# Making the attention operands during the first chunk, spreading the first scores by TensorE, and adding x2's share in every chunk

## The diff under test

- **Sizes.** `ACT_STEPS` 10 to 9 (stages 1 to 7) and `ACT_FIRST` 9 to 10 (stage 0 from chunk 1 on), so DVE has 7 steps a chunk in the later stages and 6 in stage 0. Products are made per group of 8 row tiles with all heads (`GROUP`), still eight of them of the same 128x1056 size: group 0, both signs, then group 1, and so on, in the order in which chunks of stage 0 use them (two chunks per group).
- **Opening.** ACT and DVE share the copies of the transposed x. Four new matmuls give s of stage 0 already spread over the partitions, from a copy of W a_src in all columns. DVE's reduction over x2 moves behind its copies. The weights' transposes move ahead of the s rows on PE, and their copy ahead of all comparisons on ACT. Then ACT compares, exponentiates, compares, copies the s rows (two copies instead of eight), rounds group 0, stores the rows and compares the rest of chunk 0. x2's halves are made after that.
- **Products** are made by DVE instead of POOL, groups 1 to 3 in its chunks 0 to 3 of stage 0.
- **PE** has no pass over x2 of its own: all matmuls with the mask are 260 wide, also in stage 0, and the first attention matmul waits for x2's halves and group 0. Its two loops are written out.
- POOL's loads of chunk 1 and 2 of adj come behind the s rows, instead of behind the products; x and x2 load their quarters in the order 0, 2, 1, 3.

```diff
-ACT_STEPS = 10
-ACT_FIRST = 9
+GROUP = 8
+ACT_STEPS = 9
+ACT_FIRST = 10
+X2_FROM = 0
...
@@ gpsimd
-            pool.wait_ge(vz_scaled, 1)
-            pool.wait_ge(pe_pro, 3 * NC)
-            for j in range(2 * H):
-                wait(pool, second_ready, j + 1 - PARTS)
-                operand(pool, j)
...
+            pool.wait_ge(s_row_sums, 2)
             load_chunk(1)
             load_chunk(2)
...
@@ tensor
+            for h in range(H):
+                last = pe.matmul(ps[:, h, :], w_src_all[:, h, :], xT[:, 0:CH], start=True, stop=True)
+            last.then_inc(s_first_sums, 1)
...
             pe.wait_ge(gin_w_landed, 16 * (2 * L + 6))
...
+            last.then_inc(wt_turned, 1)
+            pe.wait_ge(xw_ready, NC)
+            pe.wait_ge(ds_ready, NC)
+            for half in range(2):
+                if half == 1:
+                    pe.wait_ge(wt_ready, 1)
+                for g in range(half * 4, half * 4 + 4):
+                    last = pe.matmul(ps[0:H, g, :], wext[:, F + H:F + 2 * H], xT[:, g * CH:(g + 1) * CH],
+                                     start=True, stop=True)
+                last.then_inc(s_row_sums, 1)
+            pe.wait_ge(s_row_ready, 2)
...
-            wait_apart(pe, [(x2_second, 1)])
-            for t in range(K):
-                wait_apart(pe, [(turned, t + 1)])
-                for c in range(NC):
-                    for k in range(K):
-                        add_x2(0, t, c, k, c == 0 and k == 0, c == NC - 1 and k == K - 1)
-            pe.wait_ge(second_ready, 2 * H)
...
+                    if first and c % 2 == 0:
+                        pe.wait_ge(second_ready, c + 2)
+                    if first and c == X2_FROM:
+                        pe.wait_ge(x2_second, 1)
...
-                            width = H * G if first else H * G + F
+                            width = H * G if first and c < X2_FROM else H * G + F
...
-            attention_chunks(pe, attend)
+            for n in range(NC):
+                attend(n, n % 2)
...
-            with pe.Fori(0, (NC - 4) // 2) as i:
-                gather(i * 2 + 4, 0, gin_masks[0], (mask_landed[0], i * 16 + 16), layers(i * 2 + 3), 2)
-                gather(i * 2 + 5, 1, gin_masks[1], (mask_landed[1], i * 16 + 16), layers(i * 2 + 4), 2)
+            for p in range(4, NC):
+                gather(p, p % 2, gin_masks[p % 2], (mask_landed[p % 2], (p // 2 - 1) * 16), layers(p - 1), 2)
...
@@ scalar
+            act.wait_ge(wt_turned, 1)
             act.activation(wt[:].rearrange("p l n -> p (l n)"),
...
+            def compare_first():
+
+                act.wait_ge(dbig_ready, 1)
+                act.wait_ge(s_first, 1)
+                for k, h in steps[0:4]:
+                    greater(0, 0, 0, k, h)
+                act.wait_ge(exp_ready, 1)
+                act.activation(vz[:, 0], ds[:, :, 0:H], ACT.Exp).then_inc(vz_ready, 1)
+                act.activation(vz[:, 1], ds[:, :, 0:H], ACT.Exp, scale=SLOPE).then_inc(vz_ready, 1)
+                act.wait_ge(exp_ready, 3)
+                act.activation(uw[:, 0], uw[:, 0], ACT.Exp).then_inc(uw_ready, 1)
+                act.activation(uw[:, 1], uw[:, 1], ACT.Exp, scale=-1.0).then_inc(uw_ready, 1)
+                for k, h in steps[4:10]:
+                    greater(0, 0, 0, k, h)
+                for half in range(2):
+                    act.wait_ge(s_row_sums, half + 1)
+                    act.activation(s_rows[:, half * 4 * CH:(half + 1) * 4 * CH],
+                                   ps[0:H, half * 4:(half + 1) * 4, :].rearrange("p b n -> p (b n)"),
+                                   ACT.Copy).then_inc(s_row_ready, 1)
+                    first_parts(half)
+                act.wait_ge(s_row_ready, 2)
+                act.dma_start(s_dram, s_rows).then_inc(s_stored, 16)
+                for k, h in steps[10:]:
+                    last = greater(0, 0, 0, k, h)
+                last.then_inc(act_steps, 1)
+                for c in range(1, NC):
+                    if c == 1:
+                        act.wait_ge(x2_scale, 1)
+                        act.wait_ge(s_stored, 16)
+                        act.activation(x2part[:, 0], x2raw, ACT.Copy, scale=x2top[:, 2:3]).then_inc(x2_first, 1)
+                    if c == 2:
+                        act.wait_ge(x2_second, 1)
+                    if 2 <= c < 5:
+                        first_parts(2 * c - 2)
+                        first_parts(2 * c - 1)
+                    wait(act, b_used, c + (1 - RING))
+                    for k, h in steps[:act_count(0, c)]:
+                        last = greater(0, 0, c, k, h)
+                    last.then_inc(act_steps, 1)
...
@@ vector
+            def product(j):
+
+                q = j % 2
+                if j >= PARTS:
+                    dve.wait_ge(second_ready, j + 1 - PARTS)
+                dve.tensor_copy(part[j % PARTS][:, :, FH], vz_den[:, q, operand_tiles(j), :].rearrange(
+                    "p t h -> p (t h)")).then_inc(den_cols, 1)
+                dve.tensor_tensor(part[j % PARTS][:, :, 0:FH],
+                                  xw[:, operand_tiles(j), :].rearrange("p t (h f) -> p (t h) f", h=H),
+                                  vz[:, q, operand_tiles(j), :].rearrange("p t h -> p (t h)").unsqueeze(2)
+                                  .to_broadcast([P, GROUP * H, FH]), ALU.mult).then_inc(part_ready, 1)
...
+            def open_stage():
+
+                for j in range(2):
+                    product(j)
+                for t in range(K):
+                    turn(0, 0, t)
+                for j in range(2):
+                    second_parts(j)
+                for j in range(2, 4):
+                    product(j)
+
+            def feed_first_chunk(c):
+
+                if c == 1:
+                    dve.wait_ge(x2_first, 1)
+                    dve.scalar_tensor_tensor(out=x2part[:, 1], in0=x2raw, scalar=x2top[:, 2:3],
+                                             in1=x2part[:, 0], op0=ALU.mult,
+                                             op1=ALU.subtract).then_inc(x2_second, 1)
+                if 2 <= c < 5:
+                    for j in (2 * c - 2, 2 * c - 1):
+                        second_parts(j)
+                if 2 <= c < 4:
+                    for j in (2 * c, 2 * c + 1):
+                        product(j)
...
                     if c > 0:
                         mask_group(n, par, c - 1)
+                    if first:
+                        feed_first_chunk(c)
```

## The computation

```
hp = x @ W, cut into 4 heads of 32
s, d = per head, hp . a_src and hp . a_dst
e[h,i,j] = leaky_relu(s[h,i] + d[h,j], 0.2) where adj[i,j] > 0, else -inf
x = layernorm(x + elu(softmax_j(e) @ hp))
out1 = 3 layers relu(h @ W1.T + b1) on (2 + eps1) * (adj @ x)
out2 = the same with W2, b2, eps2 on (2 + eps2) * (adj @ x2)
x = layernorm(x + concat(out1, out2) @ Wm.T + bm)
```

## Where the time went without the edit

| | us |
|---|---|
| median of 3 runs (773.71 to 776.27) | 775.47 |
| the profiled execution | 774.95 |
| its span, first to last instruction | 773.2 |
| PE busy in the span | 690.3 |
| ACT busy | 565.6 |
| DVE busy | 498.8 |
| POOL busy | 243.8 |

### Its profile

How to read it: one execution, slowest core, us unless ns; L and a number is a source line. 1 busy time by engine, 2 the same in 40 slices (tenths; PEclk the granted TensorE clock), 3 DMA queues, 4 the chain that set the end, 5 groups by cost and what they waited for, 6 DMA issues and landing times.

```text
span 773.2 us, 17381 instructions
## 1 busy us (share of the span) xinstructions
PE 690.3 (89%) x7288; PEld 564.3 (73%) x7288; DVE 498.8 (65%) x797; ACT 565.6 (73%) x815; POOL 243.8 (32%) x253
## 2 busy tenths in 40 slices
PE   2637698699889999979999999999999999999994
PEld 2516698599789999969989999999995444454542
DVE  0548976987948889876979979988786211111102
ACT  1446999999999999988999999999932132222223
POOL 2229923223733652740544405305313000000000
PEclk9877899899989999989999999999999999999998
DMA  8970999921870790690296110001006103332001
GB/s 190 142 134 16 166 106 136 182 28 83 132 75 1 175 112 4 169 113 9 97 126 67 24 35 15 2 2 29 2 2 233 41 14 136 137 133 107 32 14 27
DMA packets 36082, 62.77 MB, mean 81 GB/s; under 512 B 4516, under 2 KB 26276, under 8 KB 34468
## 3 DMA queue, kind: packets, MB, share of 16 engines
q0 software_dynamic: 18432, 16.79, 23.7%
q1 hardware_dynamic: 17568, 44.84, 19.7%
q10 hardware_dynamic: 8, 0.07, 0.1%
HBM read 95.16 MB, written 16.84 MB: 145 GB/s over the span
## 4 chain that ended last, share of the span: by engine, by line
PE 49%; ACT 37%; issue 5%; POOL 3%; DMA 3%; DVE 2%; SPq 1%; ACTq 0%; DVEq 0%; POOLq 0%
ACT ring L679 36%; PE ps L604 15%; PE ps L559 13%; PE ps L570 12%; PE ps L586 6%; DMA ring<-in_L_gnn_x_dram 3%; POOL sums L319 2%; PE ps L594 2%; PE ps L518 1%; PE ps L512 1%; POOL sums L318 1%; DVE x2top L798 1%; POOL ring L319 0%; ACT sums L708 0%; PE ps L612 0%
## 5 line engine op out<-in xcount | busy, mean ns | idle before, releaser
L679 ACT ACTIVATE ring<-s_all,dbig 128x512 fp8e4<-128x512 f32 x643 | 466.5, 855 | 8.7 <-PE ps L559 8.2
L559 PE MATMUL ps<-parts,ring 128*128 128x132 f16 x4096 | 413.9, 224 | 29.6 <-ACT sums L708 13.0
L570 PE MATMUL ps<-parts,maskT 128*128 128x260 f16 (+1 forms) x2048 | 382.7, 268 | 0.0
L559 PEld LDWEIGHTS ps<-parts,ring 128*128 128x128 fp8e4 x4096 | 322.3, 98 | 57.0 <-issue 32.1
L913 DVE TENSOR_SCALAR ring<-s_all,dneg 128x512 uint8<-128x512 f32 x381 | 201.9, 622 | 51.2 <-PE ps L559 50.8
L892 DVE TENSOR_TENSOR ring<-ring,maskT 128x2048 int32<-128x2048 int32 x64 | 149.3, 2333 | 22.7 <-ACT ring L679 22.6
L570 PEld LDWEIGHTS ps<-parts,maskT 128*128 128x128 fp8e4 x2048 | 163.1, 98 | 0.0
L1020 DVE TENSOR_TENSOR sums<-ps,xs 128x512 f32<-128x512 f32 x8 | 5.5, 692 | 134.5 <-PE ps L594 134.5
L436 POOL DMA_DIRECT2D mask<-in_adj_dram x128 | 79.9, 698 | 36.5 <-DVE maskT L829 22.7
L604 PE MATMUL ps<-maskT,mask 128*128 128x512 fp8e4 x384 | 89.6, 387 | 0.0
L768 ACT ACTIVATE s_all<-ps,bias 128x512 f32<-128x512 f32 x48 | 33.0, 687 | 61.5 <-PE ps L586 61.5
(11 more groups left out here) (106 smaller groups left out, 391.9 us busy)
## 6 DMA issues: line engine op xcount, KB each, us to landing
mask<-in_adj_dram POOLq DMA_DIRECT2D x128, 128.0 KB, 18.4
mask_words<-maskT SPq DMA_DIRECT2D x6, 2048.0 KB, 7.5
s_all<-s_rows SPq DMA_DIRECT2D x8, 1024.0 KB, 13.7
maskT<-mask_words SPq DMA_DIRECT2D x4, 2048.0 KB, 9.1
ring<-mask_words SPq DMA_DIRECT2D x2, 2048.0 KB, 11.0
xs<-in_x_dram SPq DMA_DIRECT2D x4, 512.0 KB, 9.1
ring<-in_L_gnn_x_dram SPq DMA_DIRECT2D x4, 512.0 KB, 16.0
x_sums<-sums SPq DMA_DIRECT2D x8, 256.0 KB, 10.6
```

The lines of the kernel that those rows point to most:

```text
L559: mm = pe.matmul(ps[:, bank, at:at + HB], ringf8[:, c % RING, h, cols, k], head_parts[:, c * K + k, h], start=(c == 0 and k == 0 and (h == ...
L570: mm = pe.matmul(ps[:, 2 * t + 1, HB:HB + width], maskTf8[:, par, c, cols, k], z_x2_part[:, c * K + k, r, 0:width], start=False, stop=done ...
L679: return act.activation(ringf8[:, c % RING, h, :, k], s_all[:, par, h, :], ACT.Relu, bias=dbig[:, c * K + k, h:h + 1], scale=STEP_GAIN, sa ...
```

## Measured

New time over old: 0.9673, so faster.

The changed kernel takes **749.86** (median of 4 runs, 748.09 to 751.10) against 775.23 of the kernel before, measured beside it (773.71 to 776.27): a ratio of 0.9673, 95% interval 0.9647 to 0.9698. Its profiled execution took 749.65, of which 747.5 is span.

A forecast was written before the change was run, and what follows sets the result against it. Bound varied by stage: late-ending opening, ACT in stages 0 and 1, ACT and PE level later. 142.1 to stage 1, plus 0.9, 358.3, 59.40 and 190.3, made 751.0 of span, 753 as time; range 743 to 769.

The forecast's parts named there:

- The weights' landing: Opening: last weight transfer lands at 46.85, unchanged, and holds everything; ACT's copy of the weights ends at 48.9.
- PE's first matmul: End of opening: PE's first attention matmul starts at 76.7, after DVE makes x2's second half, 12 earlier than 88.68.
- the third rival: Opening: DVE's products and second parts take 3.04 each wherever POOL is; gain gone, 776 to 778; chance 0.05.
- PE's stage 0: Stage 0 on PE: from 76.7 it ends at 138.5, with waits for DVE at 140 or 141.
- The drop: Ahead of stage 1: PE idles 1 to 3, which may lower its clock; half taken, 0.9.
- The idle time ahead of stage 4: PE's loop turn: written out, the 4.94 of "issue" becomes 0.32, and the 1.8 of lowered clock goes too.
- is ahead by the end: Stage 1: ACT, 53.8 a stage against PE's 59.40, starts level and gets ahead; the idle 5.67 before stage 2 goes.
- The sum: Whole kernel: stage 1's start, drop, seven stages and second layer give 751.0 of span, 753 as time.
- The first rival: Stages 1 to 7: DVE becomes the bound, a stage takes 62.8, 3.1 longer; 772; chance 0.08.
- The second rival: Stage starts: idle time and clock drops stay ahead of stages 2 and 4, 7.5 and 6.4 on top; 767; chance 0.10.
- the fourth: PE's written-out code: instructions don't keep up, each stage's start costs 6.4, seven times; 798; chance 0.06.
- The weights didn't land earlier: Opening, a rival: reordered x and x2 quarters land the weights before 46.85, up to 10 less, 743; chance 0.05.

## Looking back

### Why the prediction was right, and the steps that missed

- **The weights' landing holds the opening, and ACT's copy of them starts it.** So it was, and moving it away gave 9.7. Its size was off by 1.4: the copy ends at 50.27, not 48.9. The landing is 0.4 later, and PE's transposes take 1.97, at a granted clock of 0.50, where the sum had 1.09 of the earlier trace rows. In the kernel before PE had idled 3.10 ahead of them and ran them at 1.00, here it idles 14.37; the prediction allowed for half clock on the s rows, not here, where it lies on the path. That x2's first half still ends at 71.92, where the sum has 71.9, is luck: the stretch from the weights' copy to the end of chunk 0 takes ACT 17.7 instead of 19.3, among other things as the store's issue (0.6) costs it no time and the four exponentials take 0.9, not 1.2.
- **PE's first matmul** at 76.7 came at 77.29, with the releaser named, x2's second half (76.92). A product with its column copy takes 1.22 where the sum had 1.4, a second part 1.22 to 1.26 where it had 1.26, so the third rival falls; the store's wait is 0.29; the s rows, feared up to 14.1, take 8.07.
- **PE's stage 0** was to end at 138.5 plus 1.5 to 2.5 of waits for DVE. It ends at 138.90 and doesn't wait: this step missed. DVE's chunk takes 9.37 (its ands start at 79.36, 88.73 and 98.10), not 10.1, and the lead that it has when PE starts outlasts the chunks with products in them. **Stage 1** starts at 141.30 instead of 142.1, by ACT's copy as predicted.
- **The drop.** 0.9 was half of a drop of 1.8. PE idles 2.40, within the 1 to 3, and the clock holds. That is luck more than a forecast: in one of the experiments it fell after 2.65 of idle time, in another it held (last section).
- **Stages.** The idle time ahead of stage 4 goes, as predicted and for the reason given, and most of that ahead of stage 2; each has its own experiment. That ACT "is ahead by the end" of stage 1 missed: the prediction counted 72 steps, but nine chunks, 81 steps, lie between its copies there. ACT is busy for 60.20 of 60.20, and PE still waits 0.78 for it. From stage 2 on a stage is 59.25, not 59.72: the 0.32 of idle time that the prediction left at each start belonged to ACT's being level, and went with it, as did some of the waits within stage 6. DVE's stage is busy 55.04, against the 52.23 plus 4 taken.
- **The sum** was 751.0 of span and is 747.5: 0.8 from stage 1's start, 0.9 from the drop, 1.5 from seven stages, 0.3 from the end. Around the span lie 2.1 instead of 1.75.
- **The first rival** (DVE the bound) falls: even with eight steps on ACT the late stages are PE's. The place where DVE does get late beside POOL, the second chunk of stage 1, stood in no step of the prediction. The changed kernel passes it with 3.8 to spare (144.92 against 148.7), and it decided three of the experiments.
- **The second rival** loses by the timeline, the fourth (long rows of code are slow) by stage 4's first matmul right behind stage 3's last. The weights didn't land earlier.

### What to carry to other kernels

Price a removed pass by what lay beside it: x2's own pass cost nothing where it was, as PE idled behind it, and taking it along made stage 0 longer by 11.3, as much as PE started sooner. When one step moves from an engine that is level with the bound to one that has room, the gain is in the waits at the stage boundaries, not in the engine's busy time. And after a change that closes a gap, look at who used the gap: here DVE did its copies in it, and two versions that closed it ran slower, one of them until POOL was moved away (the other was not tried).

### What the runs showed of the hardware

DVE's step of 128x512 takes 0.41 alone and 0.91 to 1.03 beside POOL's additions (2.89 against 6.38 to 7.22 for seven), and the and 2.27 against 3.15; moving POOL by 10 moved the slow steps with it. Where the and kept its 2.27 beside POOL, in the changed kernel at 142.65, it was POOL's addition that took long, 3.04. The page "SBUF — State Buffer" of the Trainium skill, section "SBUF: two separate sides", has VectorE and GpSimd take a shared pair of ports as an exclusive lock, against VectorE operations with two SBUF inputs or in a two-port mode. The and, with two inputs, agrees, and so does a wait that falls on either engine. The step has one tensor as input and a column of scalars; whether it runs in such a mode no run here shows.

How long PE idles did not settle by itself whether its clock fell. After 2.40 of idle time the changed kernel went on at full clock; after 2.65 the kernel with PE's loop back did too, ahead of stage 1, and the one with the weights out of the way, after the same 2.65 ahead of the same stage, ran its next chunk at a mean of 0.77. Windows of 7.4 from the first matmul after the gap, in this order:

```profile
141.30:148.70 7.40, 7.40 (x96) 6.99 (x97) 7.40 (x10) 7.40 (x13) 6.12 (x5) 1.00 0.20 60
```

```profile
140.86:148.26 7.40, 7.40 (x96) 6.99 (x97) 7.40 (x10) 7.40 (x13) 6.12 (x5) 1.00 0.24 68
```

```profile
129.54:136.95 7.41, 7.41 (x77) 6.68 (x78) 7.41 (x10) 7.41 (x13) 6.14 (x5) 0.77 0.19 59
```

The second and the third hold 96 and 77 matmuls in all but the same time. At 0.77 a window of 7.40 does the work of 5.7 at full clock, so the drop cost 1.7. What made the difference is open.

The loop's turn on PE costs 5.04 though work is queued. By the Trainium skill, "Runtime: NRT & Kernel Launch", section "Instruction fetch mechanics", a taken branch to instructions that were not fetched ahead stalls the engine; the run with the loop back agrees. The second layer's loop, which is shorter, cost nothing that the runs show.
